# Reordering the opening of a two-stage attention block on one core

## What was changed

The change concerns the first some 50 us only. The shift and gain columns of the first norm are issued first, one on each issuing engine; wq1 and wk1 are loaded in halves of 512 columns; the rest of x, the first context and the bias rows are issued behind the maxima rows of the first four pairs, and wq2 and wk2 between those rows. TensorE runs 13 transposes of the identity while the first loads land. Only the groups 0 and 2 of `wt_fill` and then groups 0 and 1 of `a_fill` precede the first queries; group 1 of `wt_fill` comes behind them, group 3 with group 4 before the first scores, and groups 2 and 3 of `a_fill` behind the first three tiles of scores, on all three engines.

```diff
--- before.py
+++ after.py
@@ -44,6 +44,7 @@
 PAIR = 2
 NSB = 3
 NPS = 4
+WARM_UP = 13
 
 LEAD_PE = 3
 LEAD_ACT = 2
@@ -234,6 +235,7 @@
         x_in, x0_in, bias_in, consts, ctx_in, stored = (
             sem(n) for n in ("x_in", "x0_in", "bias_in", "consts", "ctx_in", "stored"))
         w_in = [sem(f"w{c}_in") for c in "qkv"]
+        w_rest = [sem(f"w{c}_rest_in") for c in "qk"]
         wo_in, ff_in, mt_made, mt_step, bias_added = (
             sem(n) for n in ("wo_in", "ff_in", "mt_made", "mt_step", "bias_added"))
 
@@ -331,7 +333,7 @@
             p = [Pair(0, 0, n, NP_) for n in range(4)]
             q = [("q", (p[n], FIRST_Q[n])) for n in range(4)]
             return [q[0], q[1], ("mx", (p[0], range(2))), q[2], ("mx", (p[1], range(2))), q[3],
-                    ("mx", (p[2], range(2))), ("mx", (p[3], range(1))), ("wt1", 4), ("a1", 2), ("a1", 3)]
+                    ("mx", (p[2], range(2))), ("mx", (p[3], range(1))), ("wt1", 3), ("wt1", 4)]
 
         def plan(st, pr, last):
 
@@ -432,7 +434,8 @@
 
             return slice(pr.hp % 2 * W, pr.hp % 2 * W + W)
 
-        ACT_FILLS = (1, 3, 4)
+        W_ORDER = (0, 2, 1, 3, 4, 5)
+        ACT_FILLS = (2, 3, 4)
 
         def by_act(fill):
             return fill in ACT_FILLS
@@ -479,6 +482,10 @@
 
         block = stack.enter_context(nc.Block())
 
+
+        def norm_col(n, i):
+
+            return w[f"{n}{i + 1}"].rearrange("(p o) -> p o", o=1)
 
         def load_context(sp, b):
             full = (CT - 1) * P
@@ -585,7 +592,17 @@
 
             for pr in ahead_pairs(st) if st is SELF else (C0,):
                 row(pr)
+                if st is SELF and pr.hp < 2:
+
+                    sp.wait_ge(w_ready, 3 + pr.hp)
+                    n = ("wq2", "wk2")[pr.hp]
+                    sp.dma_start(raw[0:w[n].shape[0], pr.hp, :], w[n]).then_inc(w_in[pr.hp], 16)
             if st is SELF:
+                for i, n in enumerate(("bo1", "bo2", "b_ff2")):
+                    sp.dma_start(bo[:, i, :], w[n].rearrange("(o d) -> o d", o=1).to_broadcast([P, D])).then_inc(bias_in, 16)
+                sp.dma_start(bff1[:], w["b_ff1"].rearrange("(c p) -> p c", p=P)).then_inc(bias_in, 16)
+                sp.dma_start(xs[:, QT:], x[1:B].rearrange("b (t p) d -> p (b t) d", p=P)).then_inc(x_in, 16)
+                load_context(sp, 0)
 
                 sp.wait_ge(w_ready, 6)
                 sp.dma_start(raw[0:DC, 2, :], w["wv2"]).then_inc(w_in[2], 16)
@@ -600,15 +617,16 @@
 
         @block.sync
         def _(sp):
-            for i, n in enumerate(("wq1", "wk1", "wv1")):
-                sp.dma_start(raw[:, i, :], w[n]).then_inc(w_in[i], 16)
+            sp.dma_start(bcol[:, 0:1], norm_col("b", 0)).then_inc(gb_in[0], 16)
+            for k in range(2):
+                for i, n in enumerate(("wq1", "wk1")):
+                    cols = slice(k * 512, (k + 1) * 512)
+                    sp.dma_start(raw[:, i, cols], w[n][:, cols]).then_inc((w_in, w_rest)[k][i], 16)
+            sp.dma_start(raw[:, 2, :], w["wv1"]).then_inc(w_in[2], 16)
             sp.dma_start(wo[:], w["wo1"].rearrange("(c p) d -> p c d", p=P)).then_inc(wo_in, 16)
-            sp.dma_start(xs[:, QT:], x[1:B].rearrange("b (t p) d -> p (b t) d", p=P)).then_inc(x_in, 16)
-            load_context(sp, 0)
-
-            for i, n in enumerate(("wq2", "wk2")):
-                sp.wait_ge(w_ready, 2 * i + 2)
-                sp.dma_start(raw[0:w[n].shape[0], i, :], w[n]).then_inc(w_in[i], 16)
+            for i in (1, 2):
+                sp.dma_start(gcol[:, i:i + 1], norm_col("g", i)).then_inc(gb_in[i], 16)
+                sp.dma_start(bcol[:, i:i + 1], norm_col("b", i)).then_inc(gb_in[i], 16)
             mrows(sp, SELF)
             mrows(sp, CROSS)
             for c in range(4):
@@ -751,7 +769,7 @@
             def wt_copy(i):
                 if by_act(i):
                     m, k = i // 2, i % 2
-                    act.wait_ge(w_ready, i + 1)
+                    act.wait_ge(w_ready, W_ORDER.index(i) + 1)
                     copy(wt[:, m, 4 * k:4 * k + 4, :], bank_view(WT_PS[i], P)).then_inc(w_act, 1)
 
             def a_high(i):
@@ -874,6 +892,9 @@
                         a_high(arg)
                 for pr, t in first_tiles(st, LEAD_ACT):
                     exponentials(pr, t)
+                if st is SELF:
+                    for arg in (2, 3):
+                        a_high(arg)
                 if st is CROSS:
                     scale_out(S["self"], B * NP_ - 1)
                 pairs(act, st, body)
@@ -882,16 +903,9 @@
                     scale_out(s, B * NP_ - 2)
 
 
-            for i in (1, 2, 3):
-                act.dma_start(gcol[:, i - 1:i], w[f"g{i}"].rearrange("(p o) -> p o", o=1)).then_inc(gb_in[i - 1], 16)
-                act.dma_start(bcol[:, i - 1:i], w[f"b{i}"].rearrange("(p o) -> p o", o=1)).then_inc(gb_in[i - 1], 16)
-                if i == 1:
-                    act.dma_start(xs[:, 0:QT], x[0].rearrange("(t p) d -> p t d", p=P)).then_inc(x0_in, 16)
-            for i, n in enumerate(("bo1", "bo2", "b_ff2")):
-                act.dma_start(bo[:, i, :], w[n].rearrange("(o d) -> o d", o=1).to_broadcast([P, D])).then_inc(bias_in, 16)
-            act.dma_start(bff1[:], w["b_ff1"].rearrange("(c p) -> p c", p=P)).then_inc(bias_in, 16)
-            for i in range(4):
-                wt_copy(i)
+            act.dma_start(gcol[:, 0:1], norm_col("g", 0)).then_inc(gb_in[0], 16)
+            act.dma_start(xs[:, 0:QT], x[0].rearrange("(t p) d -> p t d", p=P)).then_inc(x0_in, 16)
+            wt_copy(2)
             z_parts(SELF, 0, 0, prep_ps)
             for i in range(2):
                 a_high(i)
@@ -944,7 +958,7 @@
             def wt_copy(i):
                 if not by_act(i):
                     m, k = i // 2, i % 2
-                    dve.wait_ge(w_ready, i + 1)
+                    dve.wait_ge(w_ready, W_ORDER.index(i) + 1)
                     v.tensor_copy(wt[:, m, 4 * k:4 * k + 4, :], bank_view(WT_PS[i], P)).then_inc(w_dve, 1)
 
             def a_low(i):
@@ -1188,10 +1202,12 @@
                         wt_copy(arg)
                     if what == "a1":
                         a_low(arg)
-                if st is SELF:
-                    make_mt(((2, 1), (3, 2)))
                 for pr, t in first_tiles(st, LEAD_DVE):
                     low_part(pr, t)
+                if st is SELF:
+                    for arg in (2, 3):
+                        a_low(arg)
+                    make_mt(((2, 1), (3, 2)))
                 if st is CROSS:
                     denominators(SELF, B * NP_ - 1)
                 pairs(dve, st, body)
@@ -1253,11 +1269,10 @@
             ln_stats(S["self"], row_tiles(0), 0, 0)
             wt_copy(0)
             ln_rows(S["self"], row_tiles(0), 0, 0)
-            for i in range(1, 4):
-                wt_copy(i)
             z_parts(SELF, 0, 0, prep_ps)
             for i in range(2):
                 a_low(i)
+            wt_copy(1)
             attention(SELF)
             attention(CROSS)
             feed_forward()
@@ -1338,8 +1353,10 @@
 
             def wt_fill(i):
                 m, k = i // 2, i % 2
-                if k == 0:
+                if m == 2 or k == 0:
                     pe.wait_ge(w_in[m], 16)
+                else:
+                    pe.wait_ge(w_rest[m], 16)
                 if i == 3:
                     pe.wait_ge(w_dve, 1)
                 if i == 4:
@@ -1354,9 +1371,11 @@
             def a_fill(i):
                 k = A_ORDER[i]
                 if i == 0:
+                    pe.wait_ge(w_act, 1)
+                    pe.wait_ge(w_dve, 1)
+                if i == 2:
                     pe.wait_ge(w_act, 2)
                     pe.wait_ge(w_dve, 2)
-                if i == 2:
                     pe.wait_ge(S["self"]["qlo_done"], 3)
                 if i == 3:
                     pe.wait_ge(S["self"]["qlo_done"], 4)
@@ -1691,8 +1710,14 @@
                         wt_fill(arg)
                     if what == "a1":
                         a_fill(arg)
+                if st is SELF:
+                    pe.wait_ge(w_act, 2)
+                    pe.wait_ge(w_dve, 2)
                 for pr, t in first_tiles(st, LEAD_PE):
                     scores(pr, t)
+                if st is SELF:
+                    for arg in (2, 3):
+                        a_fill(arg)
                 if st is CROSS:
                     outputs(SELF, B * NP_ - 1, NP_ - 1, B * NP_)
                     pe.wait_ge(s["qlo_done"], 2)
@@ -1747,13 +1772,17 @@
                                  w2[:, f, :], start=f == 0, stop=f == FC - 1)
                 ins.then_inc(ff2_ready, 1)
 
+            pe.wait_ge(consts, 2)
+            for _ in range(WARM_UP):
+                nc.tensor.transpose(u_ps[:, 0:P], ident[:], ident[:])
             pe.wait_ge(mt_made, 2)
             pe.wait_ge(consts, 3)
-            for i in range(4):
+            for i in W_ORDER[0:2]:
                 wt_fill(i)
```

(1 more changed line is left out.)

## What the kernel has to compute

```python
def _layernorm(x, g, b):
    m = jnp.mean(x, axis=-1, keepdims=True)
    v = jnp.mean(jnp.square(x - m), axis=-1, keepdims=True)
    return (x - m) * jax.lax.rsqrt(v + EPS) * g + b

def _attention(x, cond, wq, wk, wv, wo, bo):        # softmax over the keys, scale 64 ** -0.5
    q = (x @ wq).reshape(B, Sq, N_HEADS, D_HEAD)
    k = (cond @ wk).reshape(B, Sk, N_HEADS, D_HEAD)
    v = (cond @ wv).reshape(B, Sk, N_HEADS, D_HEAD)
    ...
    return out @ wo + bo

h = _layernorm(x, g1, b1); x = _attention(h, h, wq1, wk1, wv1, wo1, bo1) + x
h = _layernorm(x, g2, b2); x = _attention(h, cond, wq2, wk2, wv2, wo2, bo2) + x
h = _layernorm(x, g3, b3)
a, gate = jnp.split(h @ w_ff1 + b_ff1, 2, axis=-1)
out = a * gelu(gate) @ w_ff2 + b_ff2 + x
```

## Where the time went without the edit

| | before |
|---|---|
| median of 3 runs | 1799.94 us (1799.33 to 1800.72) |
| profiled execution, its own time | 1800.84 us |
| its span in the profile | 1799.0 us |
| TensorE (PE) busy | 1776.1 us, 99% |
| ScalarE (ACT) busy | 1463.4 us, 81% |
| VectorE (DVE) busy | 1443.4 us, 80% |
| GpSimd (POOL) busy | 362.8 us, 20% |
| share of PE in the chain that ended last | 96% |
| granted TensorE clock, all 40 slices | 9 (tenths, 9 is 90% or more) |

### Its profile

One profiled execution on the slowest core, in us unless ns is written; L12 is line 12 of the kernel. 1 busy time (PEld: TensorE's weight loads), 2 busy tenths in 40 slices (PEclk: granted clock), 3 DMA queues, 4 the chain that ended last, 5 costly groups with the idle time before them and its releaser, 6 DMA issues.

```text
span 1799.0 us, 32359 instructions
## 1 busy us (share of the span) xinstructions
PE 1776.1 (99%) x10824; PEld 1544.4 (86%) x10824; DVE 1443.4 (80%) x2907; ACT 1463.4 (81%) x3192; POOL 362.8 (20%) x424
## 2 busy tenths in 40 slices
PE   7999999999999999999999999999999999999999
PEld 6888888878888888888888888888888888888887
DVE  5777777778888888888888888888888888888874
ACT  3688888867888888888888888888888888888883
POOL 0343333311121211022102201220212021201101
PEclk9999999999999999999999999999999999999999
DMA  5000010221114113311321141114211411131110
GB/s 130 2 2 2 9 33 2 39 52 40 39 41 110 39 42 72 87 41 40 95 62 39 39 112 39 39 39 112 49 39 39 116 44 39 39 98 39 39 39 25
DMA packets 136964, 90.18 MB, mean 50 GB/s; under 512 B 100128, under 2 KB 116384, under 8 KB 136800
## 3 DMA queue, kind: packets, MB, share of 16 engines
q1 hardware_dynamic: 134192, 87.77, 21.6%
q10 hardware_dynamic: 2608, 0.34, 0.2%
HBM read 11.08 MB, written 1.05 MB: 7 GB/s over the span
## 4 chain that ended last, share of the span: by engine, by line
PE 96%; DMA 1%; DVE 1%; ACT 1%; SPq 0%; issue 0%; ACTq 0%; DVEq 0%
PE bank L1557 21%; PE bank L1583 11%; PE bank L1586 11%; PE bank L1584 11%; PE bank L1518 11%; PE bank L1474 6%; PE bank L1311 3%; PE bank L1552 3%; PE bank L1514 2%; PE bank L1495 2%; PE bank L1497 2%; PE bank L1496 2%; PE bank L1538 2%; PE bank L1539 2%; PE bank L1540 2%; PE bank L1577 1%
## 5 line engine op out<-in xcount | busy, mean ns | idle before, releaser
L1100 DVE TENSOR_REDUCE mxp<-bank 128x1 f32<-128x400 f32 (+1 forms) x1024 | 561.1, 569 | 151.8 <-PE bank L1518 138.1
L1119 DVE TENSOR_TENSOR p_lo<-p,p_hi 128x512 fp32r<-128x512 f32 (+1 forms) x960 | 674.8, 703 | 8.2 <-ACT p_hi L827 7.3
L826 ACT ACTIVATE p<-bank 128x512 f32<-128x512 f32 x960 | 588.1, 613 | 16.9 <-PE bank L1557 15.0
L827 ACT ACTIVATE p_hi<-bank 128x512 fp32r<-128x512 f32 x960 | 595.8, 621 | 0.0
L1518 PE MATMUL bank<-ct_hi,q_hi 96*128 96x400 f32 (+1 forms) x1024 | 318.9, 353 | 4.9 <-DVE mxp L1100 4.9
L1583 PE MATMUL bank<-p_hi,cn_hi 128*97 128x512 f32 x768 | 314.0, 409 | 0.4 <-ACT u_sb L742 0.4
L1586 PE MATMUL bank<-p_lo,cn_hi 128*97 128x512 f32 x768 | 302.8, 394 | 0.2 <-DVE p_lo L1119 0.2
L1584 PE MATMUL bank<-p_hi,cn_lo 128*97 128x512 f32 x768 | 302.2, 394 | 0.0
L691 POOL TENSOR_TENSOR o_sum<-o_sb,o_sum 128x256 f32<-128x256 f32 x112 | 89.3, 797 | 977.9 <-ACT o_sb L793 977.9
L1557 PE MATMUL bank<-q_lo,a_both 128*128 128x256 f32 x832 | 233.8, 281 | 0.0
L1557 PE MATMUL bank<-q_hi,x_new 128*128 128x256 f32 x832 | 233.7, 281 | 0.0
(11 more groups left out here) (143 smaller groups left out, 2790.2 us busy)
## 6 DMA issues: line engine op xcount, KB each, us to landing
x_new<-wt SPq DMA_DIRECT2D x128, 112.0 KB, 2.2
a_both<-wt SPq DMA_DIRECT2D x128, 112.0 KB, 2.2
x_new<-wt SPq DMA_DIRECT2D x128, 96.0 KB, 2.1
a_both<-wt SPq DMA_DIRECT2D x128, 96.0 KB, 2.1
x_new<-raw SPq DMA_DIRECT2D x24, 288.0 KB, 3.6
a_both<-raw SPq DMA_DIRECT2D x24, 288.0 KB, 3.3
craw<-in_ctx SPq DMA_DIRECT2D x8, 576.0 KB
q_hi<-negm SPq DMA_DIRECT2D x256, 0.5 KB, 2.0
```

What stands on the lines that cost most here:

```text
L826: nc.scalar.activation(p_32[0:kr, k, :], s_ps[bank][0:kr, :], ACT.Exp, scale=SCALE)
L827: nc.scalar.activation(p_hi[0:kr, k, :], s_ps[bank][0:kr, :], ACT.Exp, scale=SCALE).then_inc(s["exp_done"], 1)
L1100: v.tensor_reduce(mxp[:, k, n // 4, n % 4:n % 4 + 1], mx[n % len(mx)][:, 0:MXW[n % 4]], AX.X, ALU.max).then_inc(s["mx_read"], 1)
L1119: v.tensor_tensor(out=p_lo[0:kr, k, :], in0=p_32[0:kr, k, :], in1=p_hi[0:kr, k, :].bitcast(F32), op=ALU.subtract).then_inc(s["plo_done"], 1)
```

## Expected

The prediction took TensorE to bound the kernel from about 30 us: first query 3.3 us earlier, some 1.9 us left at the body's start, 0.3 us lost at pair 4, about 1.6 us gained, 1798.2 us (range 1795.6 to 1800.8).

## On the chip

New time over old: 1.0045, so close to no change.

The changed kernel takes 1808.11 us (median of 6 runs, 1805.33 to 1811.18) where the kernel before takes 1800.19 us (1799.33 to 1801.0): the ratio is 1.0045, with a 95% interval of 1.0034 to 1.0055. It is slower by about 8 us. The profiled execution took 1809.36 us, its span is 1807.6 us, 8.6 us over that of before.

A forecast was written before the change was run, and what follows sets the result against it.

The forecast's parts named there:

- 1.9 us ahead were forecast: At the body's start, after the late A groups, some 1.9 us of the opening's gain was to be left.
- TensorE bounds the kernel from 30 us on: From about 30 us TensorE never idles, so whatever shortens the opening shortens the whole by as much.
- The gain up to the first query: In the opening, the first query was to move from 17.38 us to about 14 us, 3.3 us earlier.
- x of the first sequence: In the opening, VectorE waited for x until 9.21 us; with less queued ahead it was put near 8 us.
- the later pace: In weight preparation, identity transposes should bring 16 passes from 0.20 to 0.13 us each, 1.1 us in all.
- The first tile of the second pair: Pair 1's first tile: 2.3 us earlier, with wq2 ahead of its row adding 0.5 us of issue and 512 KB.
- 1.7 us were assumed: Behind pair 1's first tile, late A groups: 1.7 us of TensorE work; VectorE's part holds the next query about 0.4 us.
- the term for the fifth pair's row: At pair 4's row, with biases, x and context now ahead of it, 0.3 us was expected lost.
- a possibility, of 5 us: Pair 4's row delayed 5 us by x, context and second weights (2.4 MB), with the kernel ending near 1802 us.
- the slack of about 1 us: Before the change, pair 4's row would land near 47 us and was needed at 48.05 us: about 1 us spare.
- The forecast of some 1.6 us gained: Whole kernel: about 1.6 us gained in sum, ending at 1798.2 us.

## Review

### Why the prediction was wrong

The main cause of the slowdown is that the row of maxima of the fifth head pair (pair 4), four DMAs of 512 bytes that must be there before the pair's scores may run, lands some 6.1 us later than before, held up in the sync queue behind the bias loads and the 1.5 MB that follow them. TensorE stands 5.24 us for it and then runs at a granted clock of 0.50 for about 6 us, which costs another 2.67 us (from the first to the second tile of that pair 6.01 us, before 3.34 us). With the four row DMAs of that pair alone moved ahead of the context, the changed kernel took 1800.60 us instead of 1808.11 us; with the biases, the rest of x and the context moved behind the first rows in the kernel before, and nothing else changed, it took 1810.99 us instead of some 1800.9 us, and without the biases among them 1800.83 us.

An earlier wait, of 1.83 us for the row of the second pair (pair 1), had by then used up what the opening gained. Against the forecast the profiled execution lost 2.5 us up to the fifth pair (1.9 us ahead were forecast, it was 0.58 us behind) and 7.8 us there (8.07 us lost, 0.3 us forecast).

Point by point:

- That TensorE bounds the kernel from 30 us on, so that a shift of the opening is a shift of the end: right. The two kernels are 8.65 us apart at 60 us and 8.6 us at the end (TensorE does wait behind 30 us, but in the kernel before only for some 8 us in all, at most 1.2 us at a time).
- The gain up to the first query was put at 3.3 us; in the profiled execution it was 5.49 us. x of the first sequence was there at 5.6 us, not near 8 us. That was to the good. But the gain is not a fixed one: in four more profiled executions of nearly the same opening the first query came 2.6 to 6.2 us earlier than before. The step that the identity transposes bring the remaining 16 passes of the weights' fold to the later pace held in one of the five (2.02 us); the others took 2.67 to 4.09 us.
- The first tile of the second pair was put 2.3 us earlier, behind a row that waits for wq2; it came 4.35 us earlier, with a wait of 1.83 us. The wait behind wq2 was seen rightly. What was left out is the clock, which falls to 0.50 behind that wait: the A groups took 3.09 us where 1.7 us were assumed (they are products for the later pairs, moved behind the first tiles of scores). Of the 1.9 us that should have been left after it, 0.71 us were left one tile later, and the next pair started 0.58 us late. With wq2 alone issued ahead of all rows the wait was 0.24 us, the clock stayed at 1.00 and the kernel took 1805.94 us.
- The step that failed is the term for the fifth pair's row, "I expect 0.3 us lost there". The delay was seen as a possibility, of 5 us and with an end near 1802 us, but it was taken for the unlikely case and mis-sized three times. First, the loads ahead of the row were counted by their 2.4 MB, and the biases, 0.2 MB, had no price of their own; but the delay came with them. With them in front the DMA engines moved 30 to 53 GB/s for some microseconds, without them 137 to 328 GB/s, and the issues behind them stood still: 6.46 us for the first two context loads (576 and 24.4 KB), which after x alone took 3.64 us. The four DMAs of the row were issued 4.6 to 4.9 us later than before, and the last took 4.52 us to land instead of 3.3 us. The kernel before held a possible sign of this: the bias vector of 4 KB took 11.4 us to land, and the context's first issue stood for 9.69 us, there also behind some 3 MB of other loads. Second, the slack of about 1 us was not there: before, the last of the four DMAs landed near 47.7 us (an estimate, its issue at 44.44 us and 3.3 us), some 0.2 us ahead of the tile at 47.89 us. Third, a delay of 5 us was priced at some 4 us, an end near 1802 us instead of 1798.2 us. The delay was 6.1 us, and its wait of 5.24 us cost 7.9 us, since the clock fell.
- The forecast of some 1.6 us gained was within the reach of the idea, not of the change: with wq2 issued ahead of all rows and the fifth pair's row ahead of the context, the reordered opening took 1797.16 us, 3.7 us less than the kernel before.

What the runs do not settle: which of the bias loads holds up the queue, and how. In the stretch from 37 to 41 us the DMA engines were busy for 0.21 and 0.35 of the time in the changed kernel, but for 0.97 and 0.77 in the kernel before with the same loads in the same order, so the two profiles do not show one picture of what is full. `b_ff1` is fetched as 128 x 8 single floats, the other three as one row of 512 bytes spread to 128 partitions; they were always moved together. The Trainium skill ("DMA: Bandwidth & Descriptors", section "Rules for kernel authors") says that a load whose last dimension is not contiguous becomes one descriptor for each element, which would point at `b_ff1`; no run here tells it apart. Nor was the kernel run without the identity transposes, so what they alone bring is open.

### What to carry to other kernels

Before a load is moved "behind" something, look for the small urgent transfer that now follows it in the same queue, and count the loads in between by how long they take to land and to issue, not by their bytes: 1.5 MB of plain rows ahead of the urgent one cost nothing here, and with 0.2 MB of scattered or broadcast biases in front of them they cost 10 us. Two remedies were measured, each worth some 7 us: the urgent row ahead of the bulk, and the biases early on another issuing engine's queue. A sign to look for beforehand is whether the queue waits for the compute engine before it issues the urgent transfer: it did, for 1.6 to 4.9 us, in the kernels whose row was in time, and not at all in those in which TensorE stood 5 us and more for it. And price a wait of TensorE of several microseconds with what its clock costs afterwards: here 5.24 us of waiting cost 7.9 us.

### What the runs showed of the hardware

- Past the opening's first 15 us, the granted clock fell to 0.50 in or behind waits of TensorE of 1.83, 2.56, 5.24, 6.96 and 7.09 us. It read 1.00 behind waits of 1.22, 1.45 and 1.51 us. A wait of 5.24 us was followed by 2.67 us more for the next tile than at 1.00.
- The same 16 passes of the weights' fold, behind the same 13 transposes, took 2.02, 2.67, 3.75, 3.76 and 4.09 us in five profiled runs, though the granted clock reads 1.00 in that stretch of each. The 16 passes of the first A groups behind them took 1.71 us in two of the runs, 1.85 us in one and 3.09 us in two, and 3.09 us is also what 16 such passes took at a granted 0.50. So the record of the clock does not show the pace of the first 15 us or so, and the transposes did not secure the fast pace in every run.
- An issue of a DMA is not always short: the context's first load (576 KB) took 9.69 us to issue before, 3.83 us after, and 0.59 us with the fifth pair's row moved ahead of it, where it came 6.8 us after the issue of x. Right behind it a load of 24.4 KB took 2.63 us to issue.
- The queue on which the four bias loads stand and the moment of their issue made 7 us: 1808.11 us on the sync queue ahead of x, 1801.09 us on ScalarE's in the opening. The Trainium skill ("DMA: Bandwidth & Descriptors", section "Issuing engines are not separate DMA queues") says that issuing from several engines saves only issue time. The two runs above change place and moment together, so they do not test that. The order within one queue mattered by itself: with the fifth pair's row alone moved ahead of the context in the sync queue, 1800.60 us instead of 1808.11 us.
